# Bilinear interaction on eight cores: SyncE waits for the landing of store s-2 before it issues store s

## The chip, the cores and the metric

The kernel runs on the 8 cores of one Trainium2 chip, each core with its own share of the rows and columns and no exchange between them. The metric is the device time of the slowest core in microseconds (us). Core numbers go from 0 to 7; cores 0 to 3 are one die, 4 to 7 the other.

## What is computed

Every sample has 32 fields with an embedding of 64 numbers. For each of the 496 pairs (i, j) with i < j, the embedding of field i goes through a 64x64 matrix of the pair's own, and the result is multiplied element by element with the embedding of field j.

```python
# r_feature_emb: (2048, 32, 64) float32, bilinear_W: (496, 64, 64) float32
i_idx, j_idx = jnp.triu_indices(nf, k=1)
v_i = feature_emb[:, i_idx, :]
v_j = feature_emb[:, j_idx, :]
proj = jnp.einsum('bpd,pde->bpe', v_i, bilinear_W)
return proj * v_j
```

The output is 2048 x 496 x 64 float32, 260 MB over the chip, against 16.8 MB of embeddings and 8.1 MB of matrices.

## The kernel before

A core takes 512 of the 2048 rows and half of the columns (32 of 64) of all pairs. It works in 32 steps: 8 chunks of the pairs (62 pairs, 1984 output columns each) times 4 tiles of 128 rows. Step s has chunk c = s // 4 and tile t = s % 4.

In each step ScalarE and GpSimd split the fields of x into a high and a low part (`split_x`), TensorE transposes them (`turn`), ScalarE copies the result from PSUM (`copy_turn`), TensorE multiplies with the chunk's matrices into PSUM (`products`), and VectorE multiplies the product with x and writes it into one of 12 stage buffers (`stage[:, s % STAGES, :]`). The matrices of the next chunk are split meanwhile (`split_w`). VectorE counts finished pieces of a step in the semaphore `unit_done`.

All DMAs are issued by SyncE, which the profile calls SP, and all go through one DMA queue that the 16 DMA engines of the core share. SP issues 4 loads of x and 8 loads of w first, without a wait between them. Then it goes through the 32 steps in order: it waits until `unit_done` says that VectorE has finished step s, and issues the store of the step's stage buffer, 128 x 1984 float32 or 992 KB. Each of the 128 rows of a store is one packet of 7936 bytes, so that a DMA engine has 8 of them for each store. Every store has the semaphore of its stage buffer, `stored[s % 12]`; its 16 engines add 1 each when their part has landed. VectorE waits for it before it writes a buffer anew, 12 steps later, and SP waits for the last 12 at the end. So any number of stores up to 12 may be issued and not landed.

Of the kernel before, what the change touches and what calls it, by code (L numbers as in the profile page):

```python
# [10 lines left out]
def bilinear_interaction_kernel(  # L11
# [35 lines left out]
    W_RAWS = CHUNKS  # L47
    W_CHUNKS = 2
    STAGES = 12
    VECTOR_SPLITS = 2  # L50
    W_COLS, CHUNK_COLS = w.shape[2], out.shape[2]

# [10 lines left out]
    def chunk_fields(c):  # L63

        return fields_of(c, 0) + fields_of(c, 1)
# [25 lines left out]
    def w_splits_at(s):  # L91


        c, t = divmod(s, TILES)
        if not VECTOR_SPLITS <= c + 1 < CHUNKS:
            return []
# [10 lines left out]
    with ExitStack() as ctx:  # L107
        def sb(name, shape, dt=fp32):
            return ctx.enter_context(nc.sbuf_tensor(name, shape, dt))

        def sem(name):
            return ctx.enter_context(nc.semaphore(name))
# [7 lines left out]
        w_sb = [sb(f"w_sb{r}", [2 * D, CHUNK_COLS], fp32r) for r in range(W_CHUNKS)]  # L120
        stage = sb("stage", [ROWS, STAGES, CHUNK_COLS])
        ident = sb("ident", [ROWS, ROWS])
# [17 lines left out]
        unit_done = sem("unit_done")  # L140
        stored = [sem(f"stored{r}") for r in range(STAGES)]

# [20 lines left out]
        def fields_through(c, field):  # L163

            return sum(len(chunk_fields(b)) for b in range(c)) + chunk_fields(c).index(field) + 1

        by_vector = fields_through(VECTOR_SPLITS - 1, chunk_fields(VECTOR_SPLITS - 1)[-1])

        def wait_for_w_lo(eng, c):

            fields = fields_through(c, chunk_fields(c)[-1])
            if c < VECTOR_SPLITS:
                eng.wait_ge(w_lo_by_vector, fields)
# [9 lines left out]
        @block.sync  # L183
        def _(sp):
            def load_x(t):
                sp.dma_start(x_sb[:, t].rearrange("b f d -> b (f d)"), x_v[t, :, :]).then_inc(x_loaded[t], 16)

            def load_w(c):
                sp.dma_start(w_raw[c % W_RAWS][:, :], w[c, :, :]).then_inc(raw_loaded[c % W_RAWS], 16)  # L189

            for n in range(TILES):
                if n < VECTOR_SPLITS:
                    load_w(n)
                load_x(n)
            for c in range(VECTOR_SPLITS, W_RAWS):
                load_w(c)

            for s in range(STEPS):
                c, t = divmod(s, TILES)
                sp.wait_ge(unit_done, units_through[s])  # L200
                sp.dma_start(out_v[c, t, :, :], stage[:, s % STAGES, :]).then_inc(stored[s % STAGES], 16)


            for s in range(STEPS - STAGES, STEPS):
                sp.wait_ge(stored[s % STAGES], 16 * (s // STAGES + 1))

# [40 lines left out]
        def _(act):  # L247
# [11 lines left out]
            def copy_turn(s):  # L259

                act.wait_ge(turned, s + 1)
                if s >= XT_STEPS:

                    act.wait_ge(products_ready, units_through[s - XT_STEPS])  # L264
                turn, stacked = turn_bank[s % TURN_BANKS], xT[s % XT_STEPS]
                n = len(chunk_fields(s // TILES)) * ROWS
                nc.scalar.copy(stacked[:, 0, 0:n], turn[:, 0:n])  # L267

                nc.scalar.copy(stacked[0:D, 1, 0:n], turn[D:2 * D, 0:n])  # L269
                nc.scalar.copy(stacked[D:2 * D, 1, 0:n], turn[0:D, 0:n]).then_inc(xT_ready, 1)  # L270
# [14 lines left out]
            copy_turn(0)  # L285
            for c in range(1, VECTOR_SPLITS):
                for field in chunk_fields(c):
# [57 lines left out]
        def _(dve):  # L345
# [9 lines left out]
            for s in range(STEPS):  # L355
                c, t = divmod(s, TILES)
                if c == 0:

                    dve.wait_ge(x_loaded[t], 16)
                if s >= STAGES:  # L360

# [61 lines left out]
```

## Time and profile before

| | us |
|---|---|
| median of 3 runs | 126.97 |
| lowest, highest | 126.84, 127.22 |
| profiled execution, slowest core | 127.4 |
| its span, from the first to the last instruction (core 2) | 125.6 |
| spans of the 8 cores | 122.2 to 125.6 |

The profiled execution took 127.4 us, 1.8 us more than the span of its slowest core. A time told below as a time in the span counts from the first instruction of the core. Read TensorE's, VectorE's and ScalarE's busy times first, then the share of time in which the 16 DMA engines are busy, and then when the issues and the landings of the stores lie in the span.

### The profile page before, as it was taken

How to read it: one execution, taken by the hardware profiler on the slowest of the kernel's cores; microseconds unless marked ns; L12 is line 12 of the kernel's file. 1: busy time of each engine (PE TensorE's matmuls, PEld its weight loads, DVE VectorE, ACT ScalarE, POOL GpSimd, SP SyncE). 2: the span in 40 equal slices, each digit the busy share in tenths (PEclk: the TensorE clock that was granted, in tenths of full speed). 3: DMA queues.
4: the chain of work that ended last, by engine and by line, in shares of the span. 5: the costliest groups of instructions: out<-in, count | busy, mean ns of one | idle time of the engine just before them, and what ended most of it. 6: DMA issues, size and time to landing. Idle time of an engine off the chain costs nothing.

```text
span 125.6 us, 1576 instructions; the slowest of 8 cores (122.2 to 125.6 us)
## 1 busy us (share of the span) xinstructions
PE 88.6 (71%) x492; PEld 76.9 (61%) x492; DVE 83.5 (67%) x131; ACT 84.7 (67%) x160; POOL 54.3 (43%) x62
## 2 busy tenths in 40 slices
PE   0002669888999599969949995999499959991000
PEld 0001358667998499959948994899399948770000
DVE  0070585777999369969982899599539986995000
ACT  4334932859999779989996899799948995500000
POOL 2002032370279808882994478467926672000000
PEclk9999999999999769999995899999859999999755
DMA  2989999999999999999999999999999999999950
GB/s 40 317 260 314 329 329 302 349 360 430 387 331 339 344 351 346 351 336 354 331 354 336 354 349 351 354 339 354 349 351 354 346 341 351 346 344 356 351 210 23
DMA packets 6344, 40.86 MB, mean 325 GB/s; under 512 B 704, under 2 KB 704, under 8 KB 5824
## 3 DMA queue, kind: packets, MB, share of 16 engines
q1 hardware_dynamic: 6336, 40.77, 95.3%
q8 instruction: 4, 0.07, 0.2%
q14 instruction: 4, 0.03, 0.1%
HBM read 8.26 MB, written 32.51 MB: 325 GB/s over the span
## 4 chain that ended last, share of the span: by engine, by line
PE 54%; ACT 14%; issue 8%; DMA 6%; DVE 4%; POOL 3%; DVEq 0%; SPq 0%; POOLq 0%; ACTq 0%
PE slot L326 43%; PE turn_bank L310 12%; DMA x_sb<-x 6%; DVE stage L368 4%; ACT xT L270 3%; ACT w_sb L280 3%; ACT xT L269 3%; ACT xT L267 2%; POOL x_parts L221 2%; ACT x_parts L257 2%; POOL w_sb L231 1%; DVEq L107 0%; SPq L189 0%; POOLq L230 0%; ACTq L264 0%
## 5 line engine op out<-in xcount | busy, mean ns | idle before, releaser
L368 DVE TENSOR_TENSOR stage<-slot,x_sb 128x928 f32<-128x928 f32 (+16 forms) x124 | 78.0, 685 | 19.6 <-PE slot L326 18.3
L326 PE MATMUL slot<-w_sb,xT 128*128 128x512 f32 (+9 forms) x368 | 79.8, 364 | 12.4 <-issue 6.0
L326 PEld LDWEIGHTS slot<-w_sb,xT 128*128 128x128 f32 x368 | 61.8, 205 | 20.6 <-issue 8.5
L231 POOL TENSOR_TENSOR w_sb<-w_raw,w_sb 64x864 fp32r<-64x864 f32 (+23 forms) x24 | 30.0, 1248 | 21.9 <-issue 15.0
L221 POOL TENSOR_TENSOR x_parts<-x_sb,x_parts 128x256 f32<-128x256 f32 x32 | 23.7, 745 | 27.3 <-ACT x_parts L257 25.9
L310 PE MATMUL turn_bank<-ident,x_parts 128*128 128x128 f32 x124 | 21.3, 300 | 12.4 <-POOL x_parts L221 12.3
L267 ACT CAST xT<-turn_bank 128x512 fp32r<-128x512 f32 (+1 forms) x32 | 18.2, 569 | 16.9 <-PE turn_bank L310 16.9
L310 PEld LDWEIGHTS turn_bank<-ident,x_parts 128*128 128x128 f32 x124 | 16.0, 154 | 15.5 <-issue 10.6
L280 ACT CAST w_sb<-w_raw 64x992 fp32r<-64x992 f32 (+30 forms) x31 | 19.0, 618 | 3.7 <-DMA w_raw<-w 3.1
L269 ACT CAST xT<-turn_bank 64x512 fp32r<-64x512 f32 (+1 forms) x32 | 18.2, 570 | 0.4
L270 ACT CAST xT<-turn_bank 64x512 fp32r<-64x512 f32 (+1 forms) x32 | 18.1, 565 | 0.4
L257 ACT CAST x_parts<-x_sb 128x256 fp32r<-128x256 f32 x32 | 12.6, 403 | 2.3 <-DMA x_sb<-x 1.9
L350 DVE TENSOR_TENSOR w_sb<-w_raw,w_sb 64x992 fp32r<-64x992 f32 (+6 forms) x7 | 5.6, 819 | 11.5 <-ACT w_sb L280 11.4
L280 ACT ACT_TABLE_LOAD x1 | 1.3, 1283 | 0.7 <-PEq L408 0.7
L212 POOL TENSOR_SCALAR_AFFINE_SELECT ident<-ident 128x128 f32<-128x128 f32 x1 | 0.3, 292 | 0.2 <-POOL ident L210 0.2
L210 POOL MEMSET ident<- 128x128 f32 x1 | 0.2, 204 | 0.3 <-POOLq L408 0.3
L408 POOL MEMSET const-float32-0.0<- 128x1 f32 x1 | 0.1, 98 | 0.2 <-issue 0.2
L408 POOL MEMSET const-bfloat16-1.0<- 128x1 bf16 x1 | 0.1, 101 | 0.0
L408 POOL MEMSET const-uint8-127<- 128x1 uint8 x1 | 0.1, 101 | 0.0
L408 POOL MEMSET const-float32-1.0<- 128x1 f32 x1 | 0.1, 98 | 0.0
## 6 DMA issues: line engine op xcount, KB each, us to landing
out<-stage SPq DMA_DIRECT2D x32, 992.0 KB, 11.1
x_sb<-x SPq DMA_DIRECT2D x4, 1024.0 KB, 13.4
w_raw<-w SPq DMA_DIRECT2D x8, 496.0 KB, 19.6
```

Source lines behind the costliest of these rows:

```text
L221: nc.gpsimd.tensor_tensor(parts[:, :, :, 1, :], step_fields(s), parts[:, :, :, 0, :], ALU.subtract).then_inc(x_lo_ready, 1)
L231: nc.gpsimd.tensor_tensor(low, raw, high.bitcast(fp32), ALU.subtract).then_inc(w_lo_by_pool, 1)
L257: nc.scalar.copy(parts[:, :, :, 0, :].bitcast(fp32r), step_fields(s)).then_inc(x_hi_ready, 1)
L267: nc.scalar.copy(stacked[:, 0, 0:n], turn[:, 0:n])
L269: nc.scalar.copy(stacked[0:D, 1, 0:n], turn[D:2 * D, 0:n])
L270: nc.scalar.copy(stacked[D:2 * D, 1, 0:n], turn[0:D, 0:n]).then_inc(xT_ready, 1)
L280: nc.scalar.copy(high, raw).then_inc(w_hi_ready, 1)
L310: done = nc.tensor.transpose(turn_bank[s % TURN_BANKS][:, f * ROWS:(f + 1) * ROWS], parts[:, f, :], ident[:, :])
L326: done = nc.tensor.matmul(slot[number % SLOTS][:, m * BANK + lo:m * BANK + hi], stacked[:, h, r:r + ROWS], w_sb[c % W_CHUNKS][:, a + lo:a ...
L350: nc.vector.tensor_tensor(low, raw, high.bitcast(fp32), ALU.subtract).then_inc(w_lo_by_vector, 1)
L368: done = nc.vector.tensor_tensor(stage[:, s % STAGES, a:b].rearrange("b (p e) -> b p e", e=E), slot[number % SLOTS][:, m * BANK:m * BANK + ...
L408: nc = _bacc.Bacc("TRN2", target_bir_lowering=False, num_devices=1)
```

## The change

Before it issues the store of step s, SP now also waits until the store of step s-2 has landed. Stores 0 and 1 have no such wait. Nothing else differs: the DMAs, their sizes, their order and their queue are the same, and so is all work of the other engines.

```diff
@@ -47,6 +47,7 @@
     W_RAWS = CHUNKS
     W_CHUNKS = 2
     STAGES = 12
+    IN_FLIGHT = 2
     VECTOR_SPLITS = 2
@@ -197,6 +198,10 @@
             for s in range(STEPS):
                 c, t = divmod(s, TILES)
+                if s >= IN_FLIGHT:
+
+                    f = s - IN_FLIGHT
+                    sp.wait_ge(stored[f % STAGES], 16 * (f // STAGES + 1))
                 sp.wait_ge(unit_done, units_through[s])
                 sp.dma_start(out_v[c, t, :, :], stage[:, s % STAGES, :]).then_inc(stored[s % STAGES], 16)
```

The program order of SP shows where the wait goes. Before, the 32 stores are all alike and stand behind the loads of w:

```order
L189 DMA w_raw<-w 128x992 x6
L201 DMA out<-stage 128x1984 [waits unit_done] x32
```

In the changed kernel, at the same place, two stores are as they were and the third waits for the buffer of the first, and so on:

```order
L190 DMA w_raw<-w 128x992 x6
L206 DMA out<-stage 128x1984 [waits unit_done] x2
L206 DMA out<-stage 128x1984 [waits unit_done,stored0]
L206 DMA out<-stage 128x1984 [waits unit_done,stored1]
L206 DMA out<-stage 128x1984 [waits unit_done,stored2]
```

No row moved; 30 of the 32 stores have one more semaphore to wait for.

## Rows read from the trace of the kernel before

**Rows 1.** The page: span, engines' busy time, DMA busy share and GB/s in 40 slices.
```profile
span 125.6 us, 1576 instructions; the slowest of 8 cores (122.2 to 125.6 us)
PE 88.6 (71%) x492; PEld 76.9 (61%) x492; DVE 83.5 (67%) x131; ACT 84.7 (67%) x160; POOL 54.3 (43%) x62
DMA  2989999999999999999999999999999999999950
GB/s 40 317 260 314 329 329 302 349 360 430 387 331 339 344 351 346 351 336 354 331 354 336 354 349 351 354 339 354 349 351 354 346 341 351 346 344 356 351 210 23
```

**Rows 2.** Issues of the stores (L201) and SP's waits for landings (L205), core 2.
```profile
L201 SPq DMA_DIRECT2D out<-stage x32: 332/332/347, 20.6 to 114.7; - x32
DMA to landing us min/median/max: 9.4/11.1/13.1
L205 SPq EVENT_SEMAPHORE  x6: 17/28/28, 115.0 to 125.2; - x6
```

**Rows 3.** The list of waits: what VectorE and SP waited for (us in total, times, longest).
```profile
DVE stage L368 <- PE slot L326: 18.3, 19, 2.3
DVE w_sb L350 <- ACT w_sb L280: 11.4, 2, 6.1
SPq L201 <- DVE stage L368: 95.1, 32, 11.9
```

**Rows 4.** Stretches of core 2, tail of the span: columns end with DMA share, GB/s.
```profile
core 2: us, PE busy (x) PEld busy (x) DVE busy (x) ACT busy (x) POOL busy (x), PEclk, DMA share, GB/s
119.00:120.00 1.00, 0.00 (x0) 0.00 (x0) 0.00 (x0) 0.00 (x0) 0.00 (x0) 0.50 0.97 349
120.00:121.00 1.00, 0.00 (x0) 0.00 (x0) 0.00 (x0) 0.00 (x0) 0.00 (x0) 0.50 0.68 270
121.00:122.00 1.00, 0.00 (x0) 0.00 (x0) 0.00 (x0) 0.00 (x0) 0.00 (x0) 0.50 0.34 143
122.00:123.00 1.00, 0.00 (x0) 0.00 (x0) 0.00 (x0) 0.00 (x0) 0.00 (x0) 0.50 0.11 48
123.00:124.00 1.00, 0.00 (x0) 0.00 (x0) 0.00 (x0) 0.00 (x0) 0.00 (x0) 0.50 0.10 32
124.00:125.00 1.00, 0.00 (x0) 0.00 (x0) 0.00 (x0) 0.00 (x0) 0.00 (x0) 0.50 0.04 16
124.60:124.70 0.10, 0.00 (x0) 0.00 (x0) 0.00 (x0) 0.00 (x0) 0.00 (x0) 0.50 0.01 0
```

**Rows 5.** The tail of core 5 in the same columns, and its span.
```profile
core 5: 122.2 us, clock 0.940
119.00:120.00 1.00, 0.00 (x0) 0.00 (x0) 0.00 (x0) 0.00 (x0) 0.00 (x0) 0.50 0.58 206
120.00:121.00 1.00, 0.00 (x0) 0.00 (x0) 0.00 (x0) 0.00 (x0) 0.00 (x0) 0.50 0.25 103
121.00:122.00 1.00, 0.00 (x0) 0.00 (x0) 0.00 (x0) 0.00 (x0) 0.00 (x0) 0.50 0.02 8
```

**Rows 6.** Core 2, a stretch in the middle, with the same columns.
```profile
50.00:60.00 10.00, 8.96 (x61) 8.16 (x60) 8.89 (x15) 9.27 (x19) 6.51 (x8) 1.00 1.02 348
```

**Rows 7.** The first load of w on the idle queue: issue, stretches behind it, landing.
```profile
0.74 0.37 SPq L189 DMA_DIRECT2D w_raw<-w  x1
0.70:2.20 1.50, 0.00 (x0) 0.00 (x0) 0.00 (x0) 1.28 (x1) 0.50 (x2) 1.00 0.00 0
2.20:2.30 0.10, 0.00 (x0) 0.00 (x0) 0.00 (x0) 0.00 (x0) 0.00 (x0) 1.00 0.86 119
2.90:3.20 0.30, 0.00 (x0) 0.00 (x0) 0.00 (x0) 0.00 (x0) 0.00 (x0) 1.00 0.82 198
DMA to landing us min/median/max: 4.3/4.3/4.3
```

**Rows 8.** Core 2 in the stretches where the first stores begin to move.
```profile
28.00:29.00 1.00, 1.00 (x11) 0.96 (x10) 0.86 (x1) 0.49 (x1) 0.05 (x1) 1.00 1.12 464
31.00:32.00 1.00, 1.00 (x9) 0.86 (x8) 0.59 (x2) 0.99 (x2) 0.00 (x0) 1.00 0.99 413
34.00:35.00 1.00, 1.00 (x8) 0.91 (x7) 1.00 (x2) 0.97 (x2) 0.00 (x0) 1.00 1.06 365
```

**Rows 9.** The page's table of DMA queues: packets, MB, share of 16 engines' span.
```profile
q8 instruction: 4, 0.07, 0.2%
```

## The prediction

> **What bounds the kernel now.** I read the page first. No compute engine is busy for more than 71% of the span of 125.6 us, but the DMA row stands at 9 in nearly every slice, and GB/s stays at 331 to 356 from the twelfth slice to the 38th [rows 1]. The DMA engines bound the kernel. The second view is that of the stores. They are issued from 20.6 to 114.7 us, which is (114.7 - 20.6) / 31 = 3.04 us apart, and they land 11.1 us after their issue in the median [rows 2]. The last landing is seen by SP at 125.2 us, at the very end of the span, 10.5 us after the last issue. So compute is 11 us ahead of the transfers: 11.1 / 3.0 is 3.7 stores that have been issued and not landed. The list of waits agrees: VectorE waits only for TensorE and ScalarE, never for a stage buffer, and SP only for VectorE [rows 3]. The chain that the page prints ends at VectorE, about 114.6 us; it doesn't follow the stores behind it, and their tail must be read from the stretches.
>
> That tail is the third view. At 119 to 120 us core 2 still moves 349 GB/s with a share of 0.97; then the share falls to 0.68, 0.34, 0.11, 0.10 and 0.04, and the last packets lie at 124.6 to 124.7 us [rows 4]. The 16 engines do not end together: most are done by 122 us and one or two work alone for nearly 3 us more. The bytes moved after 120.0 us are 270 + 143 + 48 + 32 + 16 = 509 KB (GB/s times us), and at 349 GB/s they would take 1.46 us. Had the engines been level, core 2 would have moved its last byte at 121.5 us and not 124.7: 3.2 us of the span are unevenness between engines. Core 5 shows a sharper tail: 206 + 103 + 8 = 317 KB behind 119.0 us, level at 119.9 us, and a span of 122.2 [rows 5], 2.3 us behind the level end, where core 2 has 125.6 - 121.5 = 4.1.
>
> **What the change does.** It removes nothing and adds one semaphore wait to 30 stores. Would these waits bind? Without the change store s is issued when VectorE is done. Store s-2 was issued 6.1 us earlier and lands 11.1 us after its issue, so 5.0 us after VectorE is done with step s. Every wait would bind by about 5 us, the backlog moves from the DMA queue to SP, and a store would then take from issue to landing 11.1 - 5.0 = 6.1 us if the rate stays. Behind the waiting instruction SP has only later stores; all loads were issued long before. VectorE needs a stage buffer back 12 steps on: 12 x 3.04 = 36.4 us from issue to issue, less one step of work and the 11.1 us to landing leaves some 22 us, so nothing upstream waits even if stores come some us later. The waits cost SP nothing by themselves, since it is idle. What changes is how the 16 engines are fed, and there are two terms, of opposite sign.
>
> Term 1, the engines kept in step. Now a fast engine goes on into the next stores of its queue while a slow one lags, store after store. With two stores in flight none can be more than two stores ahead of the slowest, and while a fast one is out of work the others have more of the bandwidth. The rows bear this out: in mid-span an engine gets 348 / (1.02 x 16) = 21.3 GB/s while it is busy [rows 6], and in the tail, where two thirds are idle, 143 / (0.34 x 16) = 26.3 GB/s [rows 4]. Its 8 packets of 7936 bytes, 63.5 KB, take 2.98 us at the first and 2.41 us at the second rate. So a lagging engine can catch up 0.57 us in each store if others pause. The full gain would be 3.2 us. I take that core 2 comes down to the sharpness of core 5: level end 121.5 + 2.3 = 123.8, a gain of 1.8 us. It is 0 where the lag is extra work of the one engine that no bandwidth gives back.
>
> Term 2, the feed of an engine that waits for a landing. Two stores in flight have to cover one round trip. No wait of this kind is in the trace, so I bound it. On the calm queue the first load is issued at 0.74 us and the first bytes move at 2.2 us: 1.5 us from issue to data [rows 7]. The last packets of the last store lie in 124.6 to 124.7 us and SP sees the landing at 125.2 [rows 4, 2]: 0.5 us from data to landing. Together 2.0 us, the low bound. The high bound: that first load needs 4.3 us to landing for 508 KB, of which 508 / (16 x 26.3) = 1.2 us is data at full engine rate, so at most 3.1 us. Beside it the engines of one store don't start together; I take 0.6 us, an estimate from the ramp from 119 GB/s at 2.2 us to 198 GB/s at 2.9 to 3.2 us [rows 7]. A cycle of two stores now lasts 2 x 3.0 = 6.0 us. With the low bound and the fast engine time it needs 2.0 + 0.6 + 2.41 = 5.0 us: 1.0 us to spare, no cost. With the high bound and the slow engine time it needs 3.1 + 0.6 + 2.98 = 6.7 us: 0.35 us more for each store, 29 x 0.35 = 10 us slower. Which end is nearer? Engines that pause are followed by a burst: when the first stores start, the core moves 464 and 413 GB/s at 28 to 32 us and only from 34 us on 365 [rows 8], so something takes in several hundred KB above the steady rate before it throttles the engines. After a pause of some tenths of a us they should run at 2.41 us a store again and the pause would cost no bandwidth. I therefore take the low end, with a small loss for hiccups: queue 8 fetches instructions 4 times for 0.2% of 16 x 125.6 us, 1.0 us of one engine each [rows 9]. Before, such a fetch hits one engine and is lost in its lag; with the change it may delay a landing. Most of it fits into the 1.0 us to spare; 0.05 us is left for each, 0.2 us in all.
>
> Here a rule speaks against the change. The Trainium skill (DMA: Bandwidth & Descriptors, Latency and other measured facts) gives an access to HBM as 0.2 us on average and 2 us at high load, and calls it the main part of a DMA's fixed cost. By it the round trip under this load would be 1.5 + 2 us and the cycle 3.5 + 0.6 + 2.41 = 6.5 us, 0.25 us more for each store, 29 x 0.25 = 7 us slower. The 0.5 us above is from a tail with idle engines, so the trace does not contradict it.
>
> The sum: 125.6 - 1.8 + 0.2 = 124.0 us span of the slowest core, plus the 1.8 us outside it, 125.8 for a profiled execution. That execution, 127.4, was 0.4 over the median of 126.97, so the median comes to **125.4 us**.
>
> **The rivals.**
> - Starved engines (slower). Landings under full load come later than in the tail, and the engines have nothing to do between two stores. It decides from the point where round trip, start spread and engine time exceed 6.0 us, which is a round trip over 3.0 us with the fast engine time and over 2.4 us with the slow one. The middle, 2.8 + 0.6 + 2.8 = 6.2 us, is 0.1 us a store, 3 us, which with little of term 1 gives about 129; the high bound gives 137. For it: the margin is thin, the receipt under load is in no row, and a burst seen once, before 34 us, is no proof that a short pause brings it back. Against it: that burst, and the fast rate per engine in the tail. The page's figure above is a case of this rival and shares its chance.
> - A wash. The lag of the slow engines is their own extra work, and stays, or what is leveled is lost again in short pauses: 126.6 to 127.3. For it: the instruction fetches add 4.0 us in all, as long as the tail of core 2, and if they hit one engine they are work that none can take over. Against it: other cores have the same program and core 5 is 3.4 us shorter.
> - More than the forecast. All cores level off fully and the lighter load raises the rate too: the whole 3.2 us instead of 1.8 gives 124.0, and 1% more rate over the 92 us from 32 to 124 takes off another 0.9. For it: the rate of 365 GB/s at 34 us. Against it: from there on the rate is 331 to 356 whatever is queued.
> - No effect since the waits don't bind: all but excluded by the 5.0 us above; 127.0 then.
>
> **How the numbers follow.** I take 0.30 for leveling as forecast (124.6 to 126.5), 0.12 for more than it (below 124.6), 0.20 for the wash, 0.36 for starvation and 0.02 for no effect. A measurement of this kernel tells 0.3% from no change, 0.4 us. Of the wash 0.05 falls below 126.6 by a little more than that, so faster is 0.30 + 0.12 + 0.05 = 0.47; same is 0.14; slower is starvation and the rest of the wash, 0.39. Leveling stays the likeliest single place, though close; its own range is 124.6 to 126.5. The range for all: below, the 0.12 case down to 123.8; above, starvation up to 131.5 us, which is 4.5 us or 0.15 us a store, and leaves out its far end, some 1 in 8.
>
> **What the profile of the changed kernel would show.** The issues of the stores end some 5 us later, near 119 us, and the time to landing falls from 11.1 to about 6 us: this shows that the waits bind. SP's wait for DMA out<-stage is long, its wait for VectorE short. If term 1 is right, the spans of the eight cores draw together, and the DMA share falls from 0.9 to nothing within about 2 us. If term 2 is nil, GB/s stays near 350 in mid-span, with a DMA share perhaps a little under 1 but a higher rate per busy engine. Starvation would show as a share of 0.9 or lower, with GB/s well under 345 and landings more than 3.0 us apart. The prediction is wrong if the round trip under load, from the last data of a store to the first data of the next that waits for it, is over about 2.8 us.

## The result

The changed kernel takes 125.22 us in the median of 4 runs (124.90 to 125.71), the kernel before 127.09 us beside it (126.84 to 127.43). The ratio is 0.985, with a 95% interval of 0.982 to 0.989: 1.9 us or 1.5% faster. Measured once more beside the runs with half stores below, the changed kernel came to 125.64 against 127.03 us, ratio 0.990 (0.987 to 0.993). The forecast was 125.4 us.

The page of the changed kernel, of its slowest core, now core 4. The span was 125.6 us before.

```profile
span 123.5 us, 1606 instructions; the slowest of 8 cores (121.6 to 123.5 us)
PE 88.9 (72%) x492; PEld 77.2 (63%) x492; DVE 83.7 (68%) x131; ACT 84.7 (69%) x160; POOL 54.4 (44%) x62
DMA  2999999999999699999999999989999999794994
GB/s 40 297 277 313 324 332 323 341 319 429 365 365 355 244 411 365 357 342 350 347 342 352 370 357 339 334 342 329 373 360 393 350 337 352 280 391 165 424 378 175
```

The compute engines' busy times are as before [rows 1]. The GB/s row is no longer even: 244 stands in it, then 411, and later 280, 391, 165, 424. Behind each pause there is a burst. At the end it falls from 378 to 175 to nothing, where before it stood at 210 and 23 in the last two slices.

The issues of the stores, the time to landing, and what SP waited for (us in total, times, longest):

```profile
L206 SPq DMA_DIRECT2D out<-stage x32: 332/332/348, 20.6 to 118.2; - x32
DMA to landing us min/median/max: 4.6/5.9/12.2
SPq L206 <- DMA out<-stage: 72.3, 30, 5.3
SPq L206 <- DVE stage L373: 15.6, 2, 12.1
SPq L205 <- DVE stage L373: 9.1, 7, 2.6
```

All 30 new waits ended with a landing, the median time to landing fell from 11.1 us [rows 2] to 5.9, and the last issue moved from 114.7 us in core 2 and 113.4 us in core 4 to 118.2 us in core 4. At 7 stores SP waited for VectorE first (L205), and then still for the landing. The spans of the cores have drawn together, from 122.2 to 125.6 us before to 121.6 to 123.5. VectorE still waits for no stage buffer. Now the stretches of core 4 at the end and in mid-span (the last two columns are DMA share and GB/s), the tail to be read against that of core 2 before [rows 4]:

```profile
40.00:100.00 60.00, 52.24 (x313) 47.49 (x312) 47.25 (x79) 52.25 (x101) 38.76 (x42) 0.91 0.96 351
100.00:110.00 10.00, 8.39 (x49) 6.81 (x48) 8.30 (x15) 6.96 (x13) 3.56 (x4) 1.00 0.89 332
120.00:121.00 1.00, 0.00 (x0) 0.00 (x0) 0.00 (x0) 0.00 (x0) 0.00 (x0) 0.50 0.90 381
121.00:122.00 1.00, 0.00 (x0) 0.00 (x0) 0.00 (x0) 0.00 (x0) 0.00 (x0) 0.50 0.67 278
122.00:123.00 1.00, 0.00 (x0) 0.00 (x0) 0.00 (x0) 0.00 (x0) 0.00 (x0) 0.50 0.02 8
```

For the same core 4 of the kernel before, whose span was 124.9 us, the first, the second and the whole tail read:

```profile
40.00:100.00 60.00, 51.82 (x323) 47.24 (x321) 48.32 (x81) 53.27 (x103) 39.38 (x43) 0.94 1.01 349
100.00:110.00 10.00, 8.38 (x47) 6.83 (x46) 8.32 (x15) 5.73 (x11) 2.90 (x3) 1.00 1.02 349
119.00:125.00 6.00, 0.00 (x0) 0.00 (x0) 0.00 (x0) 0.00 (x0) 0.00 (x0) 0.50 0.33 130
```

The long thin tail is gone: a share of 0.67 is followed by 0.02. Behind 120 us the changed core 4 moves 381 + 278 + 8 = 667 KB, level at 349 GB/s by 121.9 us, and its last packet starts before 123. The price is small. From 40 to 100 us the engines are busy for 0.96 of the time and not 1.01, and still move 351 GB/s against 349; from 100 to 110 us something is lost, 332 against 349. The mean of all eight cores from 40 to 100 us is 350 GB/s in both kernels, so the change does not make the memory faster either. The level end of this core was 119 + 6 x 130 / 349 = 121.2 us before and is 121.9 now. So the pauses cost 0.7 us there, and the leveling gave back 2.1: the span ends 1.6 us behind the level end and not 3.7.

### The profile page after: what moved, and what is told of

It is laid out like the page before. It is cut to its first block, busy times and chain, and to the rows that moved or that the text cites. A ratio compares the mean times of both kernels' runs of the same rounds, so it can differ in the third digit from the quotient of the medians.

```text
span 123.5 us, 1606 instructions; the slowest of 8 cores (121.6 to 123.5 us)
## 1 busy us (share of the span) xinstructions
PE 88.9 (72%) x492; PEld 77.2 (63%) x492; DVE 83.7 (68%) x131; ACT 84.7 (69%) x160; POOL 54.4 (44%) x62
## 4 chain that ended last, share of the span: by engine, by line
PE 54%; ACT 14%; issue 9%; DMA 6%; DVE 5%; POOL 3%; DVEq 0%; SPq 0%; POOLq 0%; ACTq 0%
PE slot L331 42%; PE turn_bank L315 12%; DMA x_sb<-x 6%; DVE stage L373 5%; ACT xT L275 4%; ACT w_sb L285 3%; ACT xT L274 3%; ACT xT L272 2%; POOL x_parts L226 2%; ACT x_parts L262 2%; POOL w_sb L236 1%; DVEq L108 0%; SPq L190 0%; POOLq L235 0%; ACTq L269 0%
```

## What the lag is made of

Two programs with nothing but the 32 stores, whose stage buffers hold zeros, are to tell whether the stores bring their own lag. The blocks of GpSimd, ScalarE and TensorE and all loads are left out, VectorE's block becomes 12 memsets, and one of the two programs keeps the limit:

```diff
-                sp.wait_ge(unit_done, units_through[s])
+                sp.wait_ge(unit_done, min(s + 1, STAGES))
...
         @block.vector
         def _(dve):
+            for s in range(STAGES):
+                nc.vector.memset(stage[:, s, :], 0.0).then_inc(unit_done, 1)
```

> Only the 32 stores, with no limit on those in flight: the loads, all of TensorE's, ScalarE's and GpSimd's work and VectorE's products are left out, and the stage buffers hold zeros. About 3 + 32 x 2.9 = 96 us. If the lag of single engines comes from instruction fetches, which this program of few instructions hardly has, the 16 engines end together within about 1.5 us on all cores. If it comes from the stores themselves, the tail is 3 to 5 us long as before.

> The same with two in flight (the same work left out). If instruction fetches make the lag, there is nothing to level and the time is that of the run without the limit within 0.5%. If the stores themselves make it, 1.5 to 2.5 us faster.

Measured: 99.07 us (98.56 to 99.14) without the limit and 98.92 us (98.57 to 99.23) with two in flight, no difference. The tail without the limit:

```profile
30.00:90.00 60.00, 0.00 (x0) 0.00 (x0) 1.00 1.01 354
94.00:95.00 1.00, 0.00 (x0) 0.00 (x0) 1.00 0.61 214
95.00:96.00 1.00, 0.00 (x0) 0.00 (x0) 1.00 0.06 24
```

The engines of the stores alone end within little more than 1 us, and there is nothing to level. The first theory of the two holds: the lag comes from something else in the full kernel. Two more programs add one thing each to the stores alone (in the first GpSimd also makes the identity, two short instructions at the start, which the cut leaves out):

```diff
+        @block.tensor                                   # first program
+        def _(pe):
+            pe.wait_ge(ident_ready, 1)
+            for n in range(492):
+                nc.tensor.transpose(turn_bank[0][:, 0:ROWS], ident[:, :], ident[:, :])
```
```diff
+            nc.vector.memset(x_sb[:, 0], 0.0).then_inc(x_hi_ready, 1)     # second program
+            for n in range(30):
+                dve.wait_ge(x_hi_ready, n + 1)
+                nc.vector.tensor_tensor(x_sb[:, 1 + n % 3], x_sb[:, 0], x_sb[:, 0],
+                                        ALU.mult).then_inc(x_hi_ready, 1)
```

> The stores alone, no limit in flight, and beside them 492 transposes on TensorE of one 128x128 identity, as many matmuls as the full kernel has, with nothing waiting for them. The loads and all other work are left out. Theory that instruction fetches of a long program make the lag: the page shows instruction packets on queue 8 again, the last landing is later than the 96.8 us of the stores alone by up to 1.1 us for each fetch that hits the same engine, 1 to 4 us, and the tail is drawn out. Theory that the loads or the other engines' traffic make it: as the stores alone within 0.5 us.

> The stores alone, no limit in flight, and beside them 30 products of 128x2048 on VectorE, about 60 us of reads and writes of SBUF from few instructions. The loads and all other work are left out. Theory of the instruction fetches: as the stores alone, 96.8 us of span within 0.4 us and a sharp tail. Theory of the engines' traffic: a longer tail, by 1 us or more.

With TensorE's stream the program takes 101.61 us (100.97 to 102.19), 2.5 us more than the stores alone. The two ran on different chips; on the chip of this one the program with VectorE's traffic, below, had its last landing at 96.1 us, as the stores alone had (96.3 us) on theirs, so the chip is not the reason. Its page shows that TensorE is done by about 57 us (first line, 40 slices of 2.5 us) and shows queue 8 again, its four packets lie near 15, 29, 43 and 57 us (a stretch of 3 us around the first is shown behind the page's row), and its tail is drawn out:

```profile
PE   3999999999999999999999900000000000000000
q8 instruction: 4, 0.07, 0.3%
q8 instruction: 1, 0.02, 2.3%
94.00:95.00 1.00, 0.00 (x0) 0.00 (x0) 0.00 (x0) 0.00 (x0) 0.50 0.94 333
95.00:96.00 1.00, 0.00 (x0) 0.00 (x0) 0.00 (x0) 0.00 (x0) 0.50 0.39 159
96.00:97.00 1.00, 0.00 (x0) 0.00 (x0) 0.00 (x0) 0.00 (x0) 0.50 0.15 64
97.00:98.00 1.00, 0.00 (x0) 0.00 (x0) 0.00 (x0) 0.00 (x0) 0.50 0.10 40
```

The 2.3% of 16 engines in 3 us are 1.1 us of one DMA engine. The spans are uneven between cores, as in the full kernel (four of the eight shown):

```profile
core 0: 99.1 us, clock 0.813
core 1: 97.4 us, clock 0.810
core 4: 99.2 us, clock 0.802
core 5: 97.4 us, clock 0.805
```

Cores 0, 2, 4 and 6 took 98.8 to 99.2 us, the others 97.4 to 97.6; of the stores alone all took 96.4 to 96.8. In the kernel before it was the same four that were slow, 124.4 to 125.6 us against 122.2 to 123.1. So TensorE's stream alone brings both the lag and its pattern.

How much of it is the fetches can be read from the landings. A store has 16 of them in the trace, one for each DMA engine, and the lag is the time from the middle one to the last. In this program it goes from 0.2 to 0.5 us before the first fetch to 1.2 to 1.5 us behind it, on all eight cores: the 1.1 us of one fetch, held by one engine. The other three fetches do not add up. On the odd cores the lag stays at 2.0 us or less; on core 1 the second-last engine goes from 0.3 to 1.2 us behind the second fetch, so that fetch fell on another engine. On the even cores the lag grows on without steps, to some 3 us when TensorE is done at 57 us, and hardly any more after that, to 3.4 us at most. In the kernel before it reaches 3.4 to 4.3 us on the even cores and 1.9 to 2.4 us on the odd ones; on core 2 it steps from 0.9 to 2.2 us at the fetch of 39.5 us, and creeps up from there. So a fetch makes about 1.1 us of the lag. The rest comes with TensorE's work too, but its mechanism, and why the even cores have more of it, is open: no program here keeps TensorE busy without fetches. Nor is the pattern fixed: in the run with the wait only early, below, the slowest core is core 1.

With VectorE's traffic the program took 99.72 us, but the end of its span of 97.9 us is VectorE's last product: the waits of SP for landings (L203) were over at 96.1 us, where its DMA row has no instruction packets and the transfers end as sharply as those of the stores alone.

```profile
L203 SPq EVENT_SEMAPHORE  x6: 17/28/28, 82.0 to 96.1; - x6
94.00:95.00 1.00, 1.00 (x1) 0.00 (x0) 1.00 0.58 206
95.00:96.00 1.00, 0.97 (x2) 0.00 (x0) 1.00 0.02 8
```

The time that was expected, 96.8 us of span, was missed for that reason; on the transfers the expectation held. This SBUF traffic of VectorE makes no lag.

What a fetch does to the changed kernel can be seen at the first of them. Core 4 fetches instructions between 36 and 39 us, and the stretches behind it read:

```profile
q8 instruction: 1, 0.02, 3.2%
41.00:42.00 1.00, 0.00 (x0) 0.00 (x0) 0.79 (x3) 0.99 (x3) 0.78 (x3) 1.00 1.05 373
42.00:43.00 1.00, 0.66 (x3) 0.64 (x4) 0.00 (x0) 0.96 (x3) 0.92 (x2) 1.00 0.22 87
43.00:44.00 1.00, 1.00 (x7) 0.91 (x6) 0.52 (x1) 0.22 (x1) 0.77 (x2) 0.58 0.74 310
44.00:45.00 1.00, 1.00 (x5) 0.90 (x4) 0.54 (x1) 0.66 (x2) 0.02 (x1) 0.50 1.07 436
45.00:46.00 1.00, 1.00 (x5) 0.90 (x5) 0.28 (x1) 0.99 (x2) 0.00 (x0) 0.50 0.98 405
```

SP issues a store at 38.4, and the next not before 42.6 us, since a landing is late; the other engines run dry (0.22 and 87 GB/s), and then all of them move 436 and 405 GB/s. Before, core 4 has its first fetch at 39.7 us. Its lag goes from 0.9 to 1.9 us there, and the other engines go on, at 349 GB/s from 42 to 43 us (first line). The second line is core 2 before from 27 to 28 us, just ahead of the 464 GB/s from which the prediction took its burst [rows 8]. With a share of 0.96 it is no pause, so that burst was of another kind, where the first stores take over from the last loads:

```profile
42.00:43.00 1.00, 0.76 (x4) 0.71 (x5) 0.00 (x0) 0.96 (x3) 0.88 (x2) 1.00 0.99 349
27.00:28.00 1.00, 1.00 (x6) 0.80 (x7) 0.48 (x2) 0.24 (x1) 0.69 (x1) 1.00 0.96 329
```

## How many in flight, and when

```diff
-    IN_FLIGHT = 2
+    IN_FLIGHT = 3        # first run below;  IN_FLIGHT = 1 in the second
```

> Three stores in flight. Leveling theory: an engine may be ahead of the slowest by the stores in flight less one, less the round trip and start spread: 2 x 2.9 - 2.6 = 3.2 us here against 2.9 - 2.6 = 0.3 us with two. The lag of the slowest core before was 4 to 5 us, so only its top is cut: about 0.8 us faster than the kernel before, ratio 0.990 to 0.997, and a tail between those of the two kernels. Rival, that fewer stores in flight make the memory itself faster: the rate in mid-span would lie between too and the tail would not matter. Rival, that two already starve the engines a little: three would be faster than two, ratio below 0.985.

> One store in flight: each store pays the whole round trip. It measures what term 2 of the prediction had to bound. With the low bound 2.0 + 0.6 + 2.41 = 5.0 us a store, landings 5.0 us apart and about 33 + 31 x 5.0 = 188 us of span; with the high bound 3.1 + 0.6 + 2.41 = 6.1 us a store and 222 us. The starvation theory that two in flight are on the edge wants 5.8 us a store or more.

Three in flight: 127.33 us against 127.41, ratio 1.000 (0.997 to 1.002), no gain. The expectation was missed. SP waited for 28 landings, but the tail of its slowest core is as long as before:

```profile
DMA to landing us min/median/max: 8.2/8.9/11.8
121.00:122.00 1.00, 0.00 (x0) 0.00 (x0) 0.00 (x0) 0.00 (x0) 0.00 (x0) 0.50 0.27 103
122.00:123.00 1.00, 0.00 (x0) 0.00 (x0) 0.00 (x0) 0.00 (x0) 0.00 (x0) 0.50 0.16 63
123.00:124.00 1.00, 0.00 (x0) 0.00 (x0) 0.00 (x0) 0.00 (x0) 0.00 (x0) 0.50 0.06 24
```

One in flight: 163.86 us (163.33 to 164.52), ratio 1.284, below the whole range of 188 to 222 us of span that was expected; the span was 162.0 us. This shows the reason for both misses: the round trip that I had bounded by 2.0 to 3.1 us, plus 0.6 for uneven starts, is 1.7 us in all. In the median a store takes 4.1 us from issue to landing. Of this 2.4 us is the data of an engine at the fast rate (the 2.41 us of the prediction, an estimate), which leaves 1.7 us, uneven starts included. (The issues are 4.4 us apart in the mean, since some stores take longer.) One of them, issued at 120.7 us, in stretches:

```profile
DMA to landing us min/median/max: 4.1/4.1/4.1
121.30:121.40 0.10, 0.00 (x0) 0.00 (x0) 0.00 (x0) 0.00 (x0) 0.00 (x0) 0.50 0.00 0
121.40:121.60 0.20, 0.00 (x0) 0.00 (x0) 0.00 (x0) 0.00 (x0) 0.00 (x0) 0.50 0.66 278
122.00:124.00 2.00, 0.00 (x0) 0.00 (x0) 0.00 (x0) 0.00 (x0) 0.00 (x0) 0.50 0.93 385
124.00:124.20 0.20, 0.00 (x0) 0.00 (x0) 0.00 (x0) 0.00 (x0) 0.00 (x0) 0.50 0.04 0
```

The first data moves 0.7 us behind the issue, against 1.5 us of the very first load of the program [rows 7], from which I had it. An engine can then be ahead of the slowest by about (stores in flight - 1) x 2.9 - 1.7 us: 1.2 us with two, 4.1 with three. A lag of 3 to 5 us is cut by two, and hardly by three. The landings bear this out. Late in the span (95 to 118 us) the time from the first to the last of a store's 16 landings was 4.9 to 5.3 us on the even cores before, 4.1 to 4.6 us with three in flight, and 1.0 to 1.6 us with two (medians of a core; right behind a fetch up to 3.2).

Next, the wait in a part of the steps only:

```diff
-                if s >= IN_FLIGHT:
+                if s >= 20:                       # first run below
+                if IN_FLIGHT <= s < 20:           # second run
```

> The wait only from store 20 on, 12 stores of 32. Leveling theory: a lagging engine can make up to 0.57 us a store, so 12 stores undo a lag of 3 to 5 us, and the time is that of the changed kernel, ratio 0.983 to 0.989. Rival, a gain from a better rate during the whole span: only 12/30 of it is left, ratio about 0.994.

> The wait only for stores 2 to 19, then none. Leveling theory: the lag grows anew over the last 12 stores, by some 12/30 of 3 to 4 us, so a part of the unevenness is back: ratio 0.990 to 0.996. Rival of a better rate during the span: 18/30 of the gain is kept, ratio about 0.991, with a sharp tail no part of it; the tail of the span tells them apart.

From store 20 on: 125.86 us, ratio 0.988 (0.985 to 0.992), all of the gain that the changed kernel shows in its two measurements (0.985 and 0.990) as far as this can tell. Up to store 19 only: 126.51 us, ratio 0.992 (0.989 to 0.995). Both are as the leveling theory had it. The rival of a better rate wanted 0.994 for the first, which lies outside its interval; for the second it wanted 0.991, which does not. The rate itself speaks against it, 350 GB/s in the mean of the cores with and without the change. The tails do more. Late only, then early only, slowest core of each:

```profile
121.00:122.00 1.00, 0.00 (x0) 0.00 (x0) 0.00 (x0) 0.00 (x0) 0.00 (x0) 0.50 0.71 286
122.00:123.00 1.00, 0.00 (x0) 0.00 (x0) 0.00 (x0) 0.00 (x0) 0.00 (x0) 0.50 0.07 24
```
```profile
121.00:122.00 1.00, 0.00 (x0) 0.00 (x0) 0.00 (x0) 0.00 (x0) 0.00 (x0) 0.50 0.17 71
122.00:123.00 1.00, 0.00 (x0) 0.00 (x0) 0.00 (x0) 0.00 (x0) 0.00 (x0) 0.50 0.08 32
123.00:124.00 1.00, 0.00 (x0) 0.00 (x0) 0.00 (x0) 0.00 (x0) 0.00 (x0) 0.50 0.02 8
```

With the wait only late, the end is sharp (0.71, then 0.07). With the wait only early, a thin tail is back.

## Half stores

Each store cut into two of half the columns, with a semaphore for each half:

```diff
+                for h in range(2):
+                    n = 2 * s + h - IN_FLIGHT
+                    if n >= 0:
+                        sp.wait_ge(stored[n // 2 % STAGES][n % 2], 16 * (n // 2 // STAGES + 1))
+                    sp.wait_ge(unit_done, units_through[s])
+                    cols = slice(h * HALF, (h + 1) * HALF)
+                    sp.dma_start(out_v[c, t, :, cols], stage[:, s % STAGES, cols]).then_inc(stored[s % STAGES][h], 16)
```

> The changed kernel once more, beside the two with half stores: ratio to the kernel before 0.983 to 0.989.

> Each store cut into two of half the columns, three halves in flight. The run with one store in flight gave a round trip of 4.1 - 2.4 = 1.7 us over the data time. Leveling theory with it: an engine may be ahead by (stores in flight - 1) x store time - 1.7 us: 2 x 1.45 - 1.7 = 1.2 us, the same as 2.9 - 1.7 = 1.2 with two whole stores. So the time should be that of the changed kernel within 0.4%, though only three quarters of its bytes are in flight. Rival, that the bytes in flight decide: it would lie between the changed kernel and the one with two halves.

> Half stores, four in flight: the same bytes in flight as in the changed kernel, but an engine may be ahead by 3 x 1.45 - 1.7 = 2.65 us instead of 1.2. Leveling theory: a part of the gain only, ratio 0.988 to 0.995. Rival, that the bytes in flight decide: the time of the changed kernel, 0.983 to 0.988.

> Half stores, two in flight. A cycle of two halves takes 2.9 us at the full rate; it needs the round trip of 1.7 us and 1.2 us for the data of a half, 2.9 us in all: the edge of starvation, with nothing to spare for unevenness. Starvation theory: 62 halves each late by 0.05 to 0.2 us, 3 to 12 us slower than the kernel before, ratio 1.03 to 1.10. If the true edge lay elsewhere (a round trip under 1.4 us under load), it would stay below 1.00.

| run | us | ratio to the kernel before | interval |
|---|---|---|---|
| changed kernel, whole stores, 2 in flight | 125.64 | 0.990 | 0.987 to 0.993 |
| halves, 4 in flight | 126.77 | 0.999 | 0.996 to 1.001 |
| halves, 3 in flight | 127.03 | 0.999 | 0.996 to 1.002 |
| halves, 2 in flight | 135.36 | 1.066 | 1.059 to 1.072 |

The changed kernel's 0.990 lies just above the 0.983 to 0.989 that was expected; its interval reaches in.

Two halves in flight starve the engines, as expected: 8.3 us slower, 0.13 us for each of the 62 halves that wait. This is the edge that the starvation rival spoke of: one store's bytes in flight are too few, as the run with one whole store shows too, and two stores' are enough. The expectation for three halves was missed. Its time lies between the changed kernel and two halves, where the rival, that the bytes in flight decide, had it. Its slowest core, core 0, is level at the end; the last line is core 0 of the changed kernel beside it:

```profile
40.00:100.00 60.00, 51.79 (x321) 47.09 (x320) 48.33 (x81) 53.28 (x103) 39.41 (x43) 0.94 0.90 340
123.00:124.00 1.00, 0.00 (x0) 0.00 (x0) 0.00 (x0) 0.00 (x0) 0.00 (x0) 0.50 0.45 183
40.00:100.00 60.00, 51.78 (x322) 47.15 (x321) 48.32 (x81) 53.29 (x103) 39.43 (x42) 0.94 0.94 342
```

The engines are kept in step: the 16 landings of a half spread over 1.3 to 1.9 us. What is lost is rate. From 30 to 118 us the eight cores move 346 GB/s in the mean, those of the changed kernel beside them 351; that is 1.3% of 88 us, 1.1 of the 1.4 us between the two. Four halves, with the bytes in flight of the changed kernel, came out at 0.999 too, which is less of a gain than either theory had (0.988 to 0.995, and 0.983 to 0.988). Its landings spread over 1.9 to 3.2 us, near the 2.65 us of the leveling formula, and its cores lose no rate (351 GB/s), so why nothing of the gain is left is not explained. Halves without a limit were not run, so it is open how much of this is the price of half stores themselves.

## Why the prediction was right

- *The waits bind by about 5 us, nothing upstream waits.* Right in the main: 30 waits on landings, 5.9 us to landing where 6.1 was forecast, VectorE never held up. Store by store the issues came 4.8 us later in core 4 in the median, but 3.7 us in core 2, for which the 5.0 was worked out.
- *Term 1, the engines kept in step, 1.8 us.* The mechanism is right, shown by the tails, by the landings of a store, which draw together from some 5 us on the slow cores to under 2, by late only against early only, and by the stores alone, where there is no lag and no gain. Its size was too low: by the level end of core 4, 3.7 us before its span's end in the kernel before (124.9 - 121.2), 1.6 us now (123.5 - 121.9), the leveling is worth 2.1 us there. I had taken core 5 before as the model of a level core; it had a lag of up to 2 us too.
- *Term 2, low end and 0.2 us for hiccups.* The choice of the low end was right, but its reason was not in the rows that I took it from. The 464 GB/s at 28 us came behind no pause (share 0.96 in the stretch before, shown above). That a pause is followed by a burst is seen first in the changed kernel, 436 GB/s at 44 us; from 40 to 100 us no rate was lost. Also, 2.6 us for the round trip with uneven starts were 1.7, and the hiccups cost 0.7 us in core 4 rather than 0.2, mostly behind 100 us. The missed sizes of the two terms go against each other, which is luck; of the slowest core's span 1.6 us was forecast to go, and 2.1 went (125.6 us in core 2 to 123.5 in core 4).
- *The rule of the Trainium skill (DMA: Bandwidth & Descriptors, Latency and other measured facts), 2 us for an access to HBM at high load.* By the prediction's estimate it would have made the change 7 us slower, and it was not. With two in flight the mid-span rate of 351 GB/s shows that the round trip fitted under two stores. No run here measures the receipt by itself under full load: the 1.7 us are from a run whose engines pause.
- *The wash: fetches are work of one engine that none can take over.* Half right. Each fetch does hold one engine for 1.1 us, but the four do not add up on one engine, and half or more of the lag on the slow cores is something else that comes with TensorE's work. That the lag could not be given back was wrong: the other engines' share can wait, and the lagging one then runs faster. With three stores in flight, no gain is what happened.
- *Starved engines.* Not here; it needs half the bytes in flight.

## What to carry to other kernels

When one queue keeps 16 DMA engines busy to the end, read the last microseconds in stretches: a share that fades slowly is time lost to a few engines, and a limit on the transfers in flight can take it back, as it did here. The limit has to be tighter than the lag and looser than the round trip: with N stores of time T in flight and a round trip R over the data, engines can drift by about (N - 1)T - R, here 1.2 us, and the feed holds while NT exceeds R plus the data time with something to spare for delays. The landings in five runs fit the first half of this rule. It is no promise of time: with half stores the engines drifted as it says, and nothing was gained. Here it was enough to apply the limit to the last 12 transfers.

## What the runs showed of the hardware

- The instruction stream of TensorE takes time from the data DMA: each fetch of 16 KB on queue 8 held one of the 16 engines for about 1.1 us, and at the first of them the last landing of a store slipped by as much. 492 transposes, with four fetches, made a store-only program 2.5 us longer (spans 97.4 to 97.6 us on the odd cores, 98.8 to 99.2 on the even ones, against 96.4 to 96.8); the fetches alone do not account for the even cores.
- The first DMA of the program had its data 1.5 us behind the issue, a later one on an idle queue 0.7 us.
- Behind a stretch of 1 us in which the engines were busy for 0.22 of the time, the core moved 436 and 405 GB/s, against about 350 in mid-span, so short gaps in the feed cost little.
